# Separate waits for the two heads of a pair in causal attention, and a later normalisation

**Trace summary.** How to read it: one execution, slowest core, us unless ns; L and a number is a source line. 1 busy time by engine, 2 the same in 40 slices (tenths; PEclk the granted TensorE clock), 3 DMA queues, 4 the chain that set the end, 5 groups by cost and what they waited for, 6 DMA issues and landing times.

```text
span 3635.4 us, 33813 instructions; the slowest of 8 cores (3621.7 to 3635.4 us)
## 1 busy us (share of the span) xinstructions
PE 2476.6 (68%) x11026; PEld 986.0 (27%) x11026; DVE 1007.5 (28%) x1392; ACT 1522.2 (42%) x2402; POOL 233.0 (6%) x375
## 2 busy tenths in 40 slices
PE   2995575766756976576757743119797797887976
PEld 0442121111213432121212212114343343433432
DVE  0664323222124653323131136210202202012022
ACT  0555363765743545364738727223213122122130
POOL 0000000000000000000000001111120210201101
PEclk9996666777777985666777765559898898998988
DMA  7100101000001110101010025333331333324212
GB/s 131 39 26 4 44 11 42 9 21 31 3 32 64 36 47 12 43 11 42 3 42 8 4 73 194 104 116 112 131 90 73 118 100 106 93 94 138 85 55 93
DMA packets 68826, 225.36 MB, mean 62 GB/s; under 512 B 12210, under 2 KB 16306, under 8 KB 67634
## 3 DMA queue, kind: packets, MB, share of 16 engines
q0 software_dynamic: 32960, 117.46, 11.4%
q1 hardware_dynamic: 35698, 105.74, 8.4%
HBM read 185.42 MB, written 41.94 MB: 63 GB/s over the span
## 4 chain that ended last, share of the span: by engine, by line
PE 53%; ACT 14%; DVE 13%; issue 11%; DMA 7%; another core or an unknown queue 1%; SPq 0%; DVEq 0%; POOL 0%; ACTq 0%; POOLq 0%
PE psB L908 6%; PE psA L940 6%; PE psE L908 6%; ACT RB L627 5%; PE psA L270 5%; PE psA L604 5%; PE psB L573 4%; PE psE L573 4%; DMA RS<-xs 4%; PE psA L492 4%; PE psE L940 3%; PE psB L940 3%; ACT RS L647 2%; DMA RW<-w 2%; PE psA L615 2%
## 5 line engine op out<-in xcount | busy, mean ns | idle before, releaser
L627 ACT ACTIVATE RB<-psA,kn 128x512 bf16<-128x512 f32 (+3 forms) x1280 | 727.2, 619 | 307.2 <-PE psA L604 178.2
L604 PE MATMUL psA<-RQ 64*128 64x512 bf16 (+3 forms) x1280 | 293.3, 449 | 280.2 <-ACT RB L627 262.3
L908 PE MATMUL psB<-RW,RQ 128*128 128x512 bf16 x1024 | 266.3, 407 | 118.8 <-ACT RW L915 107.7
L492 PE MATMUL psA<-RW,RB 128*128 128x512 bf16 x512 | 181.1, 517 | 164.3 <-DVE RS L504 133.1
L959 DVE TENSOR_TENSOR RS<-psA,b2s 128x1024 f32<-128x1024 f32 x16 | 18.8, 1219 | 921.0 <-PE psE L940 921.0
L940 PE MATMUL psA<-RW 128*128 128x512 bf16 x1024 | 262.8, 379 | 7.4 <-ACT RW L915 7.4
L573 PE MATMUL psE<-RB,RQ 128*65 128x512 bf16 (+3 forms) x640 | 234.0, 457 | 42.0 <-ACT RB L627 39.6
L270 PE MATMUL psA<-RW,RB 128*128 128x512 bf16 x1024 | 229.4, 383 | 41.5 <-DMA RW<-woT 28.2
L908 PE MATMUL psE<-RW,RQ 128*128 128x512 bf16 x1024 | 251.6, 390 | 0.0
L573 PE MATMUL psB<-RB,RQ 128*65 128x512 bf16 (+3 forms) x640 | 230.7, 452 | 28.4 <-ACT RB L627 26.2
L604 PEld LDWEIGHTS psA<-RQ 64*128 64x128 bf16 x1280 | 73.8, 97 | 622.9 <-issue 619.0
(11 more groups left out here) (144 smaller groups left out, 2769.0 us busy)
## 6 DMA issues: line engine op xcount, KB each, us to landing
RW<-bw2s POOLq DMA_DIRECT2D x256, 256.0 KB, 2.9
RS<-xs SPq DMA_DIRECT2D x64, 512.0 KB, 3.6
x2s<-RS SPq DMA_DIRECT2D x32, 512.0 KB, 2.9
RW<-w POOLq DMA_DIRECT2D x32, 512.0 KB, 5.4
RW<-w POOLq DMA_DIRECT2D x8, 2048.0 KB, 9.7
RS<-x2s SPq DMA_DIRECT2D x16, 512.0 KB, 5.8
bw2s<-RB POOLq DMA_DIRECT2D x32, 256.0 KB, 3.5
RW<-x2s SPq DMA_DIRECT2D x16, 512.0 KB, 6.8
```

The lines of the kernel that those rows point to most:

```text
L492: bank=bank: e.matmul(bank, attn_sup[:, hp * 512 + j * 128: hp * 512 + (j + 1) * 128], wo_b[:, hp * 1024 + piece * 512: hp * 1024 + (piece ...
L604: coff=coff, qw=qw: e.matmul(psA[:, sl * 512 + coff:sl * 512 + qw], k_fm[e64:e64 + 64, hp * S + k * 128:hp * S + (k + 1) * 128], q_fm[e64: ...
L627: k=k, hh=hh, qw=qw: e.activation(pt_sb2[k % 2][:, eh * 512 + coff: eh * 512 + qw], psA[:, sl * 512 + coff:sl * 512 + qw], AF.Exp, bias=mb ...
L908: e.matmul(ps[:, q0:q1], bw1T[:, dc * FF + fc * 128: dc * FF + (fc + 1) * 128], x2_fm[:, dc * SUP + q0:dc * SUP + q1], start=(dc == 0), st ...
```

**Old kernel.**

- time, median of 2 runs: 3639.79 us
- time of the profiled execution: 3636.91 us
- its span: 3635.4 us
- TensorE busy (matmul): 2476.6 us, 68%
- ScalarE busy: 1522.2 us, 42%
- VectorE busy: 1007.5 us, 28%
- attention of the first sequence: about 310 to 1090 us
- attention of the second sequence: about 1345 to 2101 us

**Computes.**

```python
logits = jnp.einsum('bhnd,bhmd->bhnm', Q, K) * scale
logits = jnp.where(causal, logits, -jnp.inf)
probs = jax.nn.softmax(logits, axis=-1)
attn = jnp.einsum('bhnm,bhmd->bhnd', probs, V)
...
x = _layernorm(x + attn_block(x))
x = _layernorm(x + ffn_block(x))
```

**Change tried.** Each score matmul waits for the exp that last read its own bank, where before the first one waited for both. Each value matmul waits for its own head's exp, where before the first one waited for both. `norm_tail` becomes due at 9 instead of 7 after the pair's last `kstep`.

```diff
-                        ww0 = [psA_user.get(sa), psA_user.get(sb)]
-                        if Ts == 0 and hp == 0 and k == 0:
-                            ww0 += p1_end + [m13]
                         for eh, sl in ((0, sa), (1, sb)):
-                            ww = ww0 if eh == 0 else ()
+                            ww = [psA_user.get(sl)]
+                            if Ts == 0 and hp == 0 and k == 0 and eh == 0:
+                                ww += p1_end + [m13]
                             stmm[eh] = kb.op(
...
                         if k > 0:
-                            emit_pv(0, k - 1, [prev_ex[0], prev_ex[1]])
-                            emit_pv(1, k - 1, None)
+                            emit_pv(0, k - 1, prev_ex[0])
+                            emit_pv(1, k - 1, prev_ex[1])
...
-                    pvm0 = emit_pv(0, nk - 1, [prev_ex[0], prev_ex[1]])
-                    pvm1 = emit_pv(1, nk - 1, None)
+                    pvm0 = emit_pv(0, nk - 1, prev_ex[0])
+                    pvm1 = emit_pv(1, nk - 1, prev_ex[1])
...
-                        queue.append((kstep[0] + 7, norm_tail))
+                        queue.append((kstep[0] + 9, norm_tail))
```

**Forecast.** The prediction took ScalarE's exps to bound the attention loop at high clock, with TensorE in slack. Its terms, 45 + 11 - 9 = 47 us, gave 3593 us, with 3510 to 3650 us in 8 of 10 cases.

**Effect.** Faster: a run takes 2.4% less time than it did.

The changed kernel takes 3554.48 us (median of 11 executions; 3639.23 us for the kernel before beside it). The ratio is 0.9764, 95% interval 0.9752 to 0.9776: 2.4% or 85 us faster, where 47 us were forecast. Some executions of every kernel ran longer on the cores of one half of the chip; ratios leave out those where the halves differ by more than 1%, and for the last two experiments the fastest execution stands in place of the median.

A forecast was written before the change was run, and what follows sets the result against it.

The forecast's parts named there:

- a higher clock: Six steps per pair fall from 1.54 to 1.30 us if the clock stays high: up to 90 us, possible, not likely.
- the sum: Head pair changes, first query block and output projection together: 45 + 11 - 9 = 47 us faster, 3593 us.
- the first query block: Normalisation's four matmuls fall beside the next pair's first Ln, hiding about 0.8 us in 14 pairs: 11 us gained.
- that the exps set the pace once the clock is high: Attention loop: twelve exps in 7.77 us without a gap, 1.30 us a step; split waits buy nothing there.
- the pair change: At 64 head pair changes, 0.45 us back at the first Ln and 0.25 us at step 1's exp: 45 us.
- still holds up an exp by 2.10 us: In long pairs the later normalisation delays an exp by the same 2.10 us, one step later.
- the output projection's loss: Output projection, right behind the normalisation, waits one step longer for the last head's copy: 6 x 1.5 = 9 us lost.
- The way to a slower kernel: Score matmuls no longer side by side in low-clock steps: 154 us added, 3747 us; slower by over 2% had chance 0.08.

The follow-up runs named there:

- the last two experiments: Ten unread matmuls fill TensorE's idle time in blocks 2 to 4: added to both splits alone, 3499.04 us; added to the whole change, 3478.05 us.

**Why the prediction was right or wrong.**

The kernel became 85 us faster (ratio 0.9764, interval 0.9752 to 0.9776). The forecast of 3593 us had the direction right, and 3554.48 us lies within its range of 3510 to 3650; but it gave a little over half of the gain, and two of its steps were wrong. A change of over 2%, which came, had a chance of 0.24. That the time lies in the range is owed to the room that the range left for a higher clock more than to the sum: of what was summed, some 25 + 12 - 8 = 29 us showed, and the rest came from two sources that the sum held at nothing.

**Main cause.** Two things: the split waits broke a loop between TensorE and ScalarE, which held the high-clock step at 1.30 us instead of 1.15, and the later normalisation let TensorE's clock rise earlier in a pair. The split waits, of score and value matmuls, gave 31 us (3607.23 us, ratio 0.9914, interval 13 to 49 us, with the normalisation left where it was). The later normalisation gave 53 us on top of them, against 25 us with joint waits (3613.97 us; the kernel before beside both took 3639.09 us). Most of those 53 us are TensorE's clock: when extra matmuls filled TensorE's idle time at the start of most pairs of blocks 2 to 4 and kept the clock high, the same difference shrank to some 12 to 21 us (3499.04 us against 3478.05 and 3487.43 us, single executions), of which 12 us are the first query block, which was not filled.

**Wrong: that the exps set the pace once the clock is high, and that the split waits buy nothing there.** The twelve exps in 7.77 us had no gap in the timeline, but they were paced by a loop. With three banks for two heads a step, the joint wait made each score pair wait for the exp of head 0 of the step before, and the next exp of head 0 wait for that pair. With the waits apart the step went from 1.30 to 1.15 us, and 16 exps took 9.35 us. Keeping every wait joint but using four banks, so that the exp waited for is one place older, also brought the step down, to 1.21 us on average, and the kernel to 3586.98 us. That is 52 us, more than both splits gave; part of it came outside these steps, from the steps on the diagonal and the stretches with the output projection. The Trainium skill could have raised the doubt: its page "ScalarE: Activation LUTs" (What ACT_TABLE_LOAD costs) gives about 280 + 0.833 N ns for an activation with a per-partition bias and 93 ns of overlap back to back; an estimate by it for 512 columns is 0.61 us an exp. The 0.65 us of the kernel before lie above that, and the 0.58 us after lie below, so here the measured rate decides.

**Right in kind, too large: the pair change.** 0.45 us was to come back at the first Ln, which waited for both value matmuls of the last step. Its wait fell from 0.51 to 0.26 us: the last exps have 128 columns, so little time is there to hide a matmul under. 0.25 us was to come back at the exp of step 1; that wait did go, but the exp of step 2 then waited 0.62 us where it had waited 0.41 us, as TensorE at low clock was now the later one. From the first exp of a pair to that of step 2, 3.18 us became 3.04. Together that is 0.25 + 0.14 = 0.39 us in this pair and not 0.70; for all 64 pairs an estimate of 25 us in place of 45. Splitting only the score waits gave almost nothing (3635.63 us, ratio 0.9988), because the Ln waits for value matmuls, which still waited jointly, and these stand ahead of the next score matmul in TensorE's order.

**Right: the first query block.** 0.8 us a pair was forecast from the normalisation's matmuls running beside the next pair's first Ln. A pair went from 9.84 to 9.09 us when the normalisation moved with the waits apart, and from 10.16 to 9.25 us with them joint. Over 16 pairs, 0.75 us each is 12 us, where 11 us were forecast.

**Wrong: the later normalisation "still holds up an exp by 2.10 us" in long pairs, one step later.** The price assumed a low clock in either place. In the changed kernel the clock rose less than 7 us after a pair's first exp in 174 of 240 pairs that were counted, against 20 of 240 before and none with the splits alone; so the four one-row matmuls and the steps behind them often ran at high clock. The wait was 1.18 us, and a pair of the fourth block took 1.37 us less than with the splits alone (23.87 for 25.24).

**Half right: the clock.** That a higher clock could bring up to 90 us more was named as possible, by a shorter idle time. The idle time shrank only from 3.33 to 2.91 us, and the pairs still began at low clock. The clock gained by rising sooner, through the later normalisation, which the forecast had put down as neutral in long pairs.

**Right: the output projection's loss.** It was to wait 9 us longer for the copy of the last head. Its waits for that copy, eight in each kernel, sum to 34.3 us before, 33.8 us with the splits alone, 42.1 us with the later normalisation alone and 41.6 us with the whole change, on core 2: some 8 us more by the later place. The stretches with the projection in them (a block's last pair and the next block's first), summed over both sequences on core 2, took 469.9 us before, 464.6 us with the splits alone and 465.4 us with the whole change: there the later place gained nothing, while everywhere else it did.

**The way to a slower kernel did not come about.** It was that the two score matmuls, with a wait between them, run apart in the low-clock steps that TensorE bounds, 154 us in all. In those steps they still ran side by side (0.61 us for both), with no idle time of TensorE between them, so the wait of the second was over when TensorE came to it: of the low-clock steps after a pair's first two and before its diagonal, 129 of 132 on core 2 have the two starts within 0.15 us. The Trainium skill's page "TensorEngine Tiling (Array Packing)" (Key Properties) says that different tiles can load and multiply in parallel; these rows agree. At high clock only 30 of 156 such steps have them side by side, and the score matmuls' busy time rose from 293.3 to 377.5 us, in slack. They run apart at low clock too where TensorE has slack: in the first query block it waited 0.39 and 0.51 us between the two in the steps on the diagonal, and those pairs became shorter all the same. The 154 us, like the 90 us for a higher clock, were also counted too high, with six such steps in every pair: a pair of the first block has four steps in all.

**Open:** why the clock rises sooner when the four one-row matmuls stand one step later was not settled. It did not always: in the third block of the changed kernel only 31 of 80 pairs had the early rise, and with the later place but joint waits only 24 of 80 had it in the fourth. That this follows from where in a pair the matmuls fall, and so from the pair's length, is argued, not shown.

**What to carry to other kernels.**

A row of operations without gaps doesn't prove that its engine sets the pace: divide its length by its count, compare with the shortest spacing of the same operation anywhere, and look for a loop in which buffer k is refilled only after the operation just before it. Two operations that go through a ring of three buffers in twos should wait each for its own buffer, or have a fourth: 0.15 us in 1.30 lay there, and the fourth buffer alone (52 us) gave more here than the separate waits alone (31 us). And before a small piece of work is called neutral, look at the granted clock around it: its place can decide when the clock rises.

**What the runs showed of the hardware.**

Exps of 128 x 512 from PSUM to bf16 can start 0.58 us apart, though each takes 0.68 to 0.79 us from start to end. After TensorE had stood idle for some 3 us at a pair's start, its clock was at 1.2 GHz; ten matmuls of 512 columns in that time, with no use but this, kept it at 2.4 GHz through most pairs of blocks 2 to 4 (granted clock 0.98 to 1.00) and took the changed kernel from 3554.48 to 3478.05 us. At low clock, four matmuls with one row each took 1.91 us and a step of two score and two value matmuls 1.54 us, with no idle time of TensorE in it; at high clock the step was 1.15 us.
